# Copies of z spread over the counting blocks of the Gram stages, which get two shares of the blocks each

### Which function is being tuned?

```python
x = dense_x                                       # 2048 x 13
for W, b in bot: x = relu(x @ W.T + b)            # 512, 256, 64
E = vmap(lambda tab, ix: tab[ix].sum(axis=1))     # per table: the sum of 4 gathered rows
Tcat = concatenate([x[:, None, :], E], axis=1)    # 27 vectors of 64 per sample
Z = einsum('bim,bjm->bij', Tcat, Tcat)            # Gram matrix of each sample
R = concatenate([x, Z[:, li, lj]], axis=1)        # its lower triangle
h = R                                             # 415, 512, 256, 1
for W, b in top: h = relu(h @ W.T + b)            # the last one: sigmoid
```

### What was edited?

Each stage of a group gets blocks by a list of shares: two for each of the four Gram turns, one for each of the other eight stages (before, all twelve had the same). In a Gram turn, ScalarE and VectorE no longer make all their z copies ahead of the blocks of the stage: they handle one block, then a part of the copies, then the next block, and so on; the wait for the Gram products stands behind the first block. In the last group, which has no blocks, ScalarE copies two of the four samples and VectorE the other two. TensorE's order in a stage is as before.

```diff
-STAGES = 12
+SHARES = (1, 1, 2, 2, 2, 2, 1, 1, 1, 1, 1, 1)
+STAGES = len(SHARES)
...
-            part = done * STAGES + stage + 1
-            units_before.append(sum(span_units[:s + 1]) + span_units[s + 1] * part // (size * STAGES))
+            part = done * sum(SHARES) + sum(SHARES[:stage + 1])
+            units_before.append(sum(span_units[:s + 1]) + span_units[s + 1] * part // (size * sum(SHARES)))
...
+    def z_shares(g, turn, samples, other):
+        if g == groups - 1:
+            samples = samples[:2] + other[:max(0, 2 - len(samples))]
+        copies = [(r, q) for r in samples for q in range(4)]
+        begin, end = units_before[g * STAGES + 2 + turn], units_after_stage(g, 2 + turn)
+        parts = max(1, end - begin)
+        for n in range(parts):
+            yield range(begin + n, min(begin + n + 1, end)), copies[len(copies) * n // parts:len(copies) * (n + 1) // parts]
...
             def copy_z(g, turn):
-                act.wait_ge(z_done, turns * g + turn + 1)
-                for r in ACT_SAMPLES:
-                    for q in range(4):
+                for n, (unit_range, copies) in enumerate(z_shares(g, turn, ACT_SAMPLES, DVE_SAMPLES)):
+                    kept_units(unit_range.start, unit_range.stop)
+                    if n == 0:
+                        act.wait_ge(z_done, turns * g + turn + 1)
+                    for r, q in copies:
                         last = act.activation(z_to(turn, r, q), z_from(r, q), ACT.Copy)
                 last.then_inc(z_copied_act, 1)
...
                 for turn in range(turns):
                     copy_z(g, turn)
-                    after_stage(g, 2 + turn)
...
             def copy_z(g, turn):
-                dve.wait_ge(z_done, turns * g + turn + 1)
-                for r in DVE_SAMPLES:
-                    for q in range(4):
+                for n, (unit_range, copies) in enumerate(z_shares(g, turn, DVE_SAMPLES, ACT_SAMPLES[::-1])):
+                    kept_units(unit_range.start, unit_range.stop)
+                    if n == 0:
+                        dve.wait_ge(z_done, turns * g + turn + 1)
+                    for r, q in copies:
                         last = dve.tensor_copy(z_to(turn, r, q), z_from(r, q))
                 last.then_inc(z_copied_dve, 1)
...
-                    kept_units(units_before[g * STAGES + stage], units_after_stage(g, stage))
+                    if not 2 <= stage < 6:
+                        kept_units(units_before[g * STAGES + stage], units_after_stage(g, stage))
```

### What did one profiled run look like?

How to read it: one execution, slowest core, us unless ns; L and a number is a source line. 1 busy time by engine, 2 the same in 40 slices (tenths; PEclk the granted TensorE clock), 3 DMA queues, 4 the chain that set the end, 5 groups by cost and what they waited for, 6 DMA issues and landing times.

```text
span 1859.2 us, 34750 instructions
## 1 busy us (share of the span) xinstructions
PE 1437.6 (77%) x13592; PEld 1094.5 (59%) x13592; DVE 1293.8 (70%) x2451; ACT 894.9 (48%) x1708; POOL 1275.6 (69%) x1353
## 2 busy tenths in 40 slices
PE   4666677887978879788797878786968787878855
PEld 1333355765756657566575757575756565756654
DVE  6677777787785867758677676766767677675722
ACT  4455545445454453544545354546453535444423
POOL 7777666577776676767777675767676767776660
PEclk9687788998998989889899889898989898988966
DMA  5776673452333323233232322323434243353210
GB/s 175 263 244 233 208 258 127 174 186 79 129 105 103 127 79 128 90 116 131 79 130 79 129 79 74 129 75 131 145 115 175 90 173 131 132 182 128 77 22 0
DMA packets 69114, 243.17 MB, mean 131 GB/s; under 512 B 26734, under 2 KB 37758, under 8 KB 59597
## 3 DMA queue, kind: packets, MB, share of 16 engines
q1 hardware_dynamic: 25348, 196.10, 28.3%
q0 software_dynamic: 43008, 44.13, 9.8%
q10 hardware_dynamic: 598, 0.73, 0.1%
HBM read 211.95 MB, written 28.91 MB: 130 GB/s over the span
## 4 chain that ended last, share of the span: by engine, by line
PE 59%; DVE 16%; ACT 15%; issue 6%; DMA 4%; SPq 0%; ACTq 0%; DVEq 0%
PE kept_ps L657 31%; ACT z L405 10%; PE count_ps L639 9%; DVE counts L465 7%; PE work_ps L735 6%; PE work_ps L723 4%; DMA raw<-in_kept_rows 3%; ACT counts L350 3%; DVE vec L517 3%; DVE sums L473 2%; PE work_ps L765 2%; PE work_ps L743 2%; DVE raw L479 1%; PE work_ps L667 1%; PE work_ps L709 1%
## 5 line engine op out<-in xcount | busy, mean ns | idle before, releaser
L330 POOL DMA_INDIRECT fetched<-in_emb,row_ids x1344 | 1274.1, 948 | 535.4 <-issue 398.8
L657 PE MATMUL kept_ps<-table,counts 128*128 128x192 bf16 x7840 | 861.6, 267 | 5.7 <-DVE table L484 5.2
L350 ACT ACTIVATE counts<-count_ps 128x784 bf16<-128x784 f32 x640 | 527.4, 824 | 665.0 <-PE count_ps L639 653.7
L465 DVE CAST counts<-count_ps 128x784 bf16<-128x784 f32 x640 | 622.9, 973 | 260.8 <-PE count_ps L639 240.6
L657 PEld LDWEIGHTS kept_ps<-table,counts 128*128 128x128 bf16 x7840 | 692.1, 106 | 151.7 <-issue 140.0
L639 PE MATMUL count_ps<-code_mask,lo_mask 32*128 32x392 bf16 x2560 | 247.7, 366 | 278.9 <-ACT counts L350 160.1
L639 PEld LDWEIGHTS count_ps<-code_mask,lo_mask 32*128 32x128 bf16 x2560 | 77.1, 92 | 407.0 <-issue 373.9
L405 ACT ACTIVATE z<-work_ps 32x56 f32<-32x56 f32 x768 | 197.4, 257 | 114.0 <-PE work_ps L723 105.8
L457 DVE TENSOR_SCALAR code_mask<-ramp,kept_code 128x392 bf16<-128x392 f16 x640 | 217.8, 341 | 0.0
L473 DVE TENSOR_REDUCE sums<-fetched 128x128 f32<-128x512 f32 x168 | 172.3, 1032 | 0.1
L525 DVE COPY z<-work_ps 32x56 f32<-32x56 f32 x256 | 66.6, 260 | 57.1 <-PE work_ps L723 53.0
(11 more groups left out here) (55 smaller groups left out, 556.9 us busy)
## 6 DMA issues: line engine op xcount, KB each, us to landing
table<-split_rows SPq DMA_DIRECT2D x60, 2352.0 KB
split_rows<-table SPq DMA_DIRECT2D x12, 2352.0 KB
fetched<-in_emb,row_ids POOLq DMA_INDIRECT x1344
raw<-in_kept_rows SPq DMA_DIRECT2D x84, 224.0 KB, 2.8
tw0z_sb<-in_tw0z SPq DMA_DIRECT2D x1, 1792.0 KB
row_ids<-in_sparse_idx SPq DMA_DIRECT2D x1, 660.0 KB, 9.1
bw_sb<-in_bw ACTq DMA_DIRECT2D x1, 512.0 KB
tw_sb<-in_tw SPq DMA_DIRECT2D x1, 512.0 KB
```

The costliest lines, as they stand in the source:

```text
L330: pool.indirect_dma_start(out=fetched[:, n % FETCH_RING, t, l, :], out_offset=None, in_=emb_rows, in_offset=bass.IndirectOffsetOnAxis(ap=r ...
L350: act.activation(counts_to(v, 0), counts_from(0), ACT.Copy).then_inc(low_copied, 1)
L465: dve.tensor_copy(counts_to(v, 1), counts_from(1)).then_inc(high_copied, 1)
L657: last = pe.matmul(kept_out(at), counts[:, i % 2, c, :], table[:, k % 2, c, :], start=(at % 2 == 0 and h == 0 and c == 0), stop=(h == 1 an ...
```

### How fast was the old version?

| what | value |
|---|---|
| median of 3 runs | 1864.69 us (1860.68 to 1871.21) |
| profiled execution | 1861.01 us, span 1859.2 us |
| TensorE (PE) busy | 1437.6 us, 77% |
| VectorE (DVE) busy | 1293.8 us, 70% |
| GpSimd (POOL) busy | 1275.6 us, 69% |
| ScalarE (ACT) busy | 894.9 us, 48% |
| chain that ended last, by engine | PE 59%, DVE 16%, ACT 15%, issue 6%, DMA 4% |
| of which ACT z (line 405) | 10% |

### What happened to the run time?

The kernel now needs 6.2% less time.

The changed kernel took 1750.87 us (median of 4 runs, 1748.02 to 1751.77), the kernel before 1864.95 us (4 runs): a ratio of 0.9383, 95% interval 0.9354 to 0.9412, 114 us less. The profiled execution took 1751.77 us with a span of 1750.0 us.

The account below looks back on a forecast made before the run. GpSimd's gathers were to bound the kernel: 1672 us of gathers and gaps, begun at 3.5, plus 40 us of waits end near 1715; 43 us behind them give 1758, about 1762 with a few waits (8 in 10: 1735 to 1802).

Parts of the forecast that it names:

- That the gathers come next: On GpSimd: 1344 gathers plus issue gaps, 1672 us begun at 3.5, set the time next and end near 1715 us.
- The 40 us: GpSimd's gathers: of their 135.4 us of waits for sums, 40 us stay, mostly in the unchanged head.
- The tail: Behind the last gather: 47 us needed before, less 4 us for four ScalarE copies in each last-group turn, leaving 43.
- The compute path 290 us shorter: Groups 0 to 13: 56 Gram turns, each saving 3.3 us of stall and 1.9 us of clock, about 290 us.
- The stall: Gram turns: TensorE idles about 3.3 us a turn behind ScalarE's 12 z copies; the change removes it.
- The clock: Gram turns: the stall also slows about two multiplies a turn (2.03 us against 1.10), about 1.9 us a turn saved.
- The new waits: Gram turns: copies fit under a 1.10 us multiply, so TensorE should have a block ready through the whole turn.
- The side that was feared: Gram turns: interleaved copies not hidden, about 296 blocks each waiting some 0.65 us, 192 us, giving 1871 us.

### Why was the prediction right?

The prediction said 1762 us, between 1735 and 1802; the time was 1750.9. Its mechanism held: a stall of TensorE goes, and then the gathers set the time. One of its terms, the gain on the compute path, was twice what the runs showed, behind a floor that hid it.

**The main cause.** In each of 56 Gram turns (the stages that form the products of 32 samples and copy them to z), ScalarE's twelve z copies stood ahead of the counts copy that TensorE's next block waited for (a block counts table rows on TensorE, copies the counts out and multiplies by them). Handling a block first and dealing the copies out between the blocks removes that wait. With the interleaving alone the kernel took 1748.8 us, with the doubled blocks of the Gram turns alone 1858.9, with neither 1865.7. In the traces of the full kernels, TensorE's waits for ScalarE's counts fell from 160.1 us to 3.5. Some 4 us of the gain belong to the last group, whose z copies the run with the interleaving alone splits anew as well: its four turns take 4.36 us each in place of 5.35. No run tells whether one block ahead of all the copies would have done, without dealing them out.

**That the gathers come next: right.** The prediction added up GpSimd's 1344 gathers and their issue gaps, left 40 us of waits, and had them end near 1715 us. The last one began at 1708.1 and ended at about 1709: 3.4 + 1273.1 busy + 405.3 issue gaps + 27.2 waits for sums. The 40 us were 13 too many, and the gaps 6.5 longer than in the kernel before, because fewer of them lay inside waits (13 waits for sums, not 35). Nearly all the waits left are those of the head and group 0: 25.4 of the 27.2 us lie between 200 and 400 us. With half of the gathers left out, the changed kernel took 1701.3 us and the kernel before 1848.4: the gathers hold the new kernel up by up to 50 us, and the old one by at most 17. Of the new kernel's 50, 33 lie in the last group, where TensorE waits 42.6 us for gathered rows with all gathers and 9.0 with half of them. In the head, 9 lie in the new kernel and 8 in the old.

**The tail: right.** 43 us were forecast behind the last gather: the 47 of before less four ScalarE copies in each turn of the last group. 1750.0 - 1709.1 = 41 us were measured. A Gram turn of the last group takes 4.36 us in place of 5.35, as ScalarE makes 8 copies in it and not 12.

**The compute path 290 us shorter: wrong, it was 147** (all but the gathers: 1848.4 to 1701.3 us, both with half of the gathers). Three terms of the step were mis-sized, and together they make 139 of the 143 us.

- The stall: 3.3 us a turn, 185 us in all, was taken from the end of the Gram products to the start of the next counts copy. But TensorE does that turn's first count and multiply meanwhile, and only then stands still, 2.85 us in the turn that the estimate was read from. The measured fall is 156 us.
- The clock: two slow multiplies a turn, 106 us in all, were taken from one turn and multiplied by 56. TensorE's busy time for the same matmuls fell by 58 us. The price of a slow multiply was right: before, one of 12 chunks took 1.16 us ahead of the stall, at a granted clock of 1.00, and 2.10 behind it, at 0.50, which is the engine's full 2.4 GHz and its 1.2 GHz. Their number was not. Counted in the trace of the full kernel before, 45 of the 56 turns have time at the lower rate, and 785 of the 2452 chunks multiplied in the turns ran at it for most of their time: 14 a turn, little more than one multiply of 12. In the changed kernel 8 turns have such time. The granted clock rose with that: 0.90, 0.94 and 0.93 of full speed before, 0.97, 1.00 and 1.00 after, in the stretches 500 to 600, 900 to 1000 and 1200 to 1300 us. The Trainium skill ("TensorE: Matmul & The Clock Gate", Part 1: The HAM clock gate) says that there are just these two rates, and that a hardware monitor picks one by how busy the engine has been. The trace agrees: the slow multiply stands right behind the idle 2.85 us, and in the changed kernel, without that idle time, the first multiply after the Gram products takes 1.16 us and the last of the turn (13 chunks) 1.25.
- The new waits: none were counted. The turn's last z copy now stands behind the last block's counts copy and masks, so the next Gram products, or the top layer, wait for it (+51 us). VectorE, with its z copies between the blocks, is a little later with its counts (+12): TensorE waits for them 64 times in the Gram turns, 17.5 us in all, where it never did before, and a little less elsewhere.

**The side that was feared: true in a small part.** The prediction's way to no gain was that the interleaved copies are not hidden, hold up each block of a Gram turn and cost 192 us. Those +51 and +12 us are what it came to, a third, and most of it stands at the end of a turn and not at each block.

**The doubled blocks** do shorten the compute path, by 41 us (1742.1 us without them, 1701.3 with them, half of the gathers left out in both), but the gathers hide it: with all gathers the kernel takes 1748.8 us without and 1750.9 with them. The prediction did not say that the interleaving by itself brings the rest of the kernel down to the gathers' length.

That the total came out well is thus owed to the floor and not to the sum of the gains: whether the compute path became 106 us shorter (1848.4 to 1742.1, the interleaving alone) or 147, the full kernel took about 1750 us. Without the gathers the same sum would have been 126 us too low (1575 against 1701).

### What carries over to other kernels?

When a change shortens one path by much, look for the next longest one, add it up from its own rows (count times mean, plus its issue gaps, plus the waits that the change leaves) and give that as the time; the first path's gain only has to exceed the difference. The stall that a block of small copies makes is the idle time before the instruction that waited, not the length of the copies, as the engine may still do a block of its own meanwhile. What one turn shows is not what 56 turns hold: count the slow instructions over all of them before you multiply. Copies dealt out between blocks can come back as a wait at the end of the stage, where the last of them stands behind the last block.

### What did the runs show of the hardware?

A gather cost GpSimd the same at two rates: 0.947 us with 1344 of them, 0.946 us with 672 (636 us in all), with a gap of 0.30 us between two. In these runs neither moved; the floor moved with the number of gathers and with their waits. The Trainium skill ("DMA: Bandwidth & Descriptors", SWDGE vs HWDGE vs iDMA) says that for DMAs issued from GpSimd, indirect ones too, a program on GpSimd computes the descriptors. The trace agrees in so far as the engine's time per gather stays as it is when the DMA traffic falls (from 131 to 120 GB/s on average in the kernel before).

Not expected: with half of the gathers the kernel before became 17 us faster, though no gather was on its chain. Of the 11.7 us between the profiled executions, 8.4 lie in the head, ahead of the first z copy. There ScalarE's waits for rows of the counted tables to land fell from 28.9 to 20.7 us (in the changed kernel, by the same step, from 33.2 to 20.1). That the gathers' traffic delays these loads fits both pairs of runs; no run varies the traffic alone. Where the rest of the 17 us comes from stays open.
